# Two-layer attention and FFN kernel: head in eight weight parts and two gate halves, FFN gate products in halves, one search piece moved ahead

## Chip, cores and metric

The kernel runs on one core of one Trainium2 chip. The metric is the device time of one execution in microseconds (us), lower is better. All arithmetic is float32.

## The reference

Two layers over 16 sequences of 256 tokens, width 128. Each layer is x + attention(norm(x)) * silu(ffn(norm(x))).

```python
# layer 0
q, k, v = xn @ Wq.T, xn @ Wk.T, xn @ Wv.T           # 16 query heads of 8, one key and value head
s = softmax(q k.T / sqrt(8)) v
w = softmax(xn @ gW + gb); gated = top 3 of 15 of w  # the others 0
f = sum_e gated[e] * expert_e(xn) + shared(xn) + xn  # expert: gelu(x W1 + b1) W2 + b2, 256 wide
# layer 1
scores = q k.T / sqrt(8), causal; the 32 largest of a row kept; softmax; values; projection
p = top 2 of 8 of softmax(xn @ router); expert e adds mask * mean weight * swiglu_e(xn), 512 wide
```

## The kernel before

**The head** (lines 463 to 606) normalizes all 32 tiles of 128 tokens, turns them (line 589, ScalarE copies them out at line 487) and multiplies them by the router weights (line 596). ScalarE rounds the whole first FFN weight `raw` (128 x 4352) to `w1hi` (line 490), GpSimd forms the remainder `w1lo` (line 526). VectorE then makes the gates of layer 0 from the logits (lines 550 to 577): one chain of operations over all 32 tiles. TensorE turns the gates (line 602), ScalarE copies them over `raw` (line 502), SyncE writes them to DRAM (line 473). A barrier ends the head: nothing of the main part starts ahead of it.

**The main part** works on 8 chunks of 512 tokens. A chunk of layer 0 has FFN frames ("F", 34 tiles `t` of 128 hidden columns) and then attention frames ("X", 16 pairs of heads `u`); frames ("G") with layer 1's FFN follow after chunk 7. `plan()` (line 131) lists the frames, and every engine's program runs through the same list, so that the order on each engine is fixed when the kernel is built. Into the frames from chunk 1 on, layer 1's attention is woven: each frame has one search for the 32 largest scores, on VectorE.

In an F frame a tile is three matmuls (lines 800 to 802), a Gelu on ScalarE (line 1096) into one of six buffers `hb`, for 30 of the 34 tiles the product with the expert's gate on GpSimd (line 1617, `gate_tile`), and a matmul into the accumulator (line 809), which TensorE issues four tiles later. GpSimd has more in its queue there: the remainders of the q, k projections (`split_whole`, line 1628, and `split_parts`, line 1741), for which ScalarE's next projection waits (line 1196 or 1188, since both use the buffer `full`), and from chunk 1 on 8 indirect DMAs that scatter tokens of the chunk before (line 1692), one behind each of the tiles 18 to 25.

A search (line 1363) has 8 pieces: piece 0 finds the first eight maxima, piece 1 takes them out, pieces 2 to 7 find and take (lines 1345 and 1352) the further ones, 2 to 4 for the first half of the scores, 5 to 7 for the second. In between, `select` (line 1359 on VectorE) turns what was taken into numerators with one operation on two SBUF inputs. In the frames "X" GpSimd does that instead (line 1728).

At the start of a chunk's first X frame VectorE does the first `PIECES_X` pieces of that frame's search, then whatever of other work is `behind`, and only then the row maxima of the first pairs of heads (`max0`, line 1321, and `take_off`, line 1328). TensorE's scores (line 883) rotate through three banks of PSUM, so it can't run ahead of these maxima. The other pieces come one in a step, each behind the maxima of that step:

```python
for piece in range(PIECES_X):
    search(fr.n, piece)
done = PIECES_X
...
upto = max(done, -(-8 * (k + 1) // n_steps))
```

With 8 steps in the frame, piece 5 stands in step 5, behind the tenth pair of maxima.

Of the kernel before, what the change touches and what calls it, by code (L numbers as in the profile page):

```python
# [8 lines left out]
F32 = mybir.dt.float32  # L9
# [7 lines left out]
P = 128  # L17
# [68 lines left out]
POOL_SELECTS = "X"  # L86
POOL_SPREADS = ""

PIECES_X = 5

# [115 lines left out]
def build(nc, A, out):  # L206
# [5 lines left out]
    with ExitStack() as ctx:  # L212
# [160 lines left out]


        split = sem("split")
        up_done = sem("up_done")
        act_done = sem("act_done")
        gated = sem("gated")
# [81 lines left out]
                   (cols[:, :, :], A["cols1"]), (rw1[:, :], A["rw1"]), (b1[:, :], A["b1"]), (b2[:, :], A["b2"])]  # L460
        x_dram = A["x"].rearrange("(t p) d -> p t d", p=P)

        with nc.Block(no_gpsimd_drain=True) as blk:
            @blk.sync
            def _(sp):
# [10 lines left out]
            @blk.scalar  # L476
            def _(act):
                for dst, src in first_weights:
                    act.dma_start(dst, src).then_inc(first_in, 16)
                for dst, src in weights:  # L480
                    act.dma_start(dst, src).then_inc(w_in, 16)
                act.wait_ge(aggr, NT)
                act.wait_ge(consts, 1)
                nc.scalar.activation(std[:, :], mv[:, :, 1], ACT.Sqrt, bias=epsb[:, :]).then_inc(std_done, 1)
                for q in range(NCH):
                    act.wait_ge(mi_full, q + 1)
                    nc.scalar.activation(xT[:, q * CH:(q + 1) * CH], ps[:, q % 2, :], ACT.Copy
                                         ).then_inc(xt_ready, 1)
                act.wait_ge(stage_in[0], 16)
                nc.scalar.activation(w1hi[:, :], raw[:, :], ACT.Copy).then_inc(split, 1)  # L490
                act.wait_ge(first_in, 16 * len(first_weights))
                act.wait_ge(w_in, 16 * len(weights))
                nc.scalar.activation(ident16[:, :], ident[:, :], ACT.Copy)
                nc.scalar.activation(causal16[:, :], cst[:, :], ACT.Copy)
                for m in range(2):
                    nc.scalar.activation(cols_lo[:, m, :], cols[:, m, :], ACT.Copy, scale=parts[:, m:m + 1])
                act.wait_ge(lg_dif, 1)
                nc.scalar.activation(ex[:, :, :], dif[:, :, :], ACT.Exp).then_inc(lg_exp, 1)
                act.wait_ge(split, 2)
                for n in range(8):  # L500
                    act.wait_ge(turned, n + 1)
                    last = nc.scalar.activation(gT[:, n * 512:(n + 1) * 512], ps[0:16, n, :], ACT.Copy)
                last.then_inc(kept, 1)

            @blk.gpsimd
            def _(pool):
# [15 lines left out]
                nc.gpsimd.memset(top8[:, :, :, :, :], 0.0)  # L522
                nc.gpsimd.memset(lg[:, :, NE0:NE0 + 5], MASKED).then_inc(consts, 1)

                pool.wait_ge(split, 1)
                nc.gpsimd.tensor_tensor(w1lo[:, :], raw[:, :], w1hi[:, :].bitcast(F32), ALU.subtract
                                        ).then_inc(split, 1)

            @blk.vector
            def _(dve):  # L530
# [16 lines left out]
                dve.wait_ge(scored1, 1)  # L547
                dve.wait_ge(consts, 2)
                dve.wait_ge(first_in, 16 * len(first_weights))
                nc.vector.tensor_tensor(lg[:, :, 0:NE0],  # L550
                                        ps[:, 3, :].rearrange("p (t e) -> p t e", e=16)[:, :, 0:NE0],
                                        gb0[:, :].unsqueeze(1).broadcast_to([P, NT, NE0]), ALU.add
                                        ).then_inc(lg_ready, 1)
                dve.wait_ge(lg_ready, 1)
                for t in range(NT):
                    nc.vector.max(l8[:, t, :], lg[:, t, :]).then_inc(lg_max, 1)
                dve.wait_ge(lg_max, NT)
                nc.vector.tensor_tensor(dif[:, :, :], lg[:, :, 0:NE0],
                                        l8[:, :, 0:1].broadcast_to([P, NT, NE0]), ALU.subtract
                                        ).then_inc(lg_dif, 1)  # L560
                nc.vector.tensor_copy(rep[:, :, 0:3], l8[:, :, 0:3]).then_inc(lg_ready, 1)
                dve.wait_ge(lg_ready, 2)
                for t in range(NT):
                    nc.vector.match_replace(lt[:, t, :], rep[:, t, :], lg[:, t, :], TAKEN).then_inc(lg_taken, 1)
                dve.wait_ge(lg_exp, 1)
                nc.vector.reduce_sum(ws[:, :], ex[:, :, :], AX_X).then_inc(route, 1)
                dve.wait_ge(route, 1)
                nc.vector.reciprocal(rw[:, :], ws[:, :]).then_inc(route, 1)
                dve.wait_ge(route, 2)
                dve.wait_ge(lg_taken, NT)  # L570
                nc.vector.scalar_tensor_tensor(out=dif[:, :, :], in0=lt[:, :, 0:NE0], scalar=IS_TAKEN,
                                               in1=ex[:, :, :], op0=ALU.is_lt, op1=ALU.mult
                                               ).then_inc(route, 1)
                dve.wait_ge(route, 3)
                nc.vector.tensor_tensor(gates[:, :, 0:NE0], dif[:, :, :],
                                        rw[:, :].unsqueeze(2).broadcast_to([P, NT, NE0]), ALU.mult
                                        ).then_inc(route, 1)

            @blk.tensor
            def _(pe):  # L580
                pe.wait_ge(first_in, 16 * len(first_weights))
                for q in range(NCH + 2):
# [9 lines left out]
                    if q >= 2:  # L592

                        pe.wait_ge(xt_ready, q - 1)
                        for t in range((q - 2) * CT, (q - 1) * CT):
                            last = nc.tensor.matmul(ps[:, 3, t * 16:t * 16 + NE0], xT[:, t * P:(t + 1) * P],
                                                    gw0[:, :], start=True, stop=True)
                last.then_inc(scored1, 1)
                pe.wait_ge(route, 4)
                pe.wait_ge(consts, 2)  # L600
                for t in range(NT):
                    last = nc.tensor.transpose(ps[0:16, t // 4, (t % 4) * P:(t % 4 + 1) * P],
                                               gates[:, t, :], ident[:, :])
                    if t % 4 == 3:
                        last.then_inc(turned, 1)
# [133 lines left out]
        with nc.Block(no_gpsimd_drain=True) as blk:  # L739
# [1128 lines left out]
```

## Time and profile before

| | us |
|---|---|
| median of 3 runs | 1944.22 (1944.0 to 1948.9) |
| profiled execution, its own time | 1949.71 |
| its span, first to last instruction | 1947.6 |
| TensorE busy | 1598.7 (82%) |
| VectorE busy | 1426.6 (73%) |
| ScalarE busy | 1353.7 (70%) |
| GpSimd busy | 912.0 (47%) |
| mean granted TensorE clock | 0.904 of full |

The rows further below come from the same execution. A row of the timeline gives the start and the duration in us from the start of the span, the engine (PE TensorE, PEld its weight loads, DVE VectorE, ACT ScalarE, POOL GpSimd, SP SyncE), the line, the operation, what it writes and reads, the shapes, how often in a row (xN), and in brackets how long the engine was idle ahead of it and what ended that.

### The profile page before, as it was taken

The page shows a single profiled execution, that of the slowest core. Times are in us where ns is not written, and L with a number is a line of the kernel's source. Part 1 is how long each engine was busy: PE and PEld are TensorE (multiplying, and loading weights), DVE is VectorE, ACT ScalarE, POOL GpSimd, SP SyncE. Part 2 cuts the span into 40 slices and gives each one's busy share as a digit, 9 for nine tenths or more (in the row PEclk, how much of TensorE's full clock was granted, in tenths as well). Part 3 has the DMA queues.
Part 4 walks back from the last instruction along what each step waited for, and adds up shares of the span by engine and source line. Part 5 has one row for each costly group of instructions (what it writes and reads, how often), then busy time and mean ns, then how long its engine had stood idle before and what let it go on. Part 6 is the DMA issues. An engine that isn't in the chain of part 4 may idle for free.

```text
span 1947.6 us, 35797 instructions
## 1 busy us (share of the span) xinstructions
PE 1598.7 (82%) x11102; PEld 1052.2 (54%) x11102; DVE 1426.6 (73%) x6603; ACT 1353.7 (70%) x2652; POOL 912.0 (47%) x851
## 2 busy tenths in 40 slices
PE   4699998988998898898899899767989888897333
PEld 4455555655655655655565555554656566665222
DVE  5214879977987888887897887887867676769464
ACT  2356877876876887886787787536887778786433
POOL 2351742652562482381372365123554555555673
PEclk9999999999999999999999899857999999997555
DMA  4231121121130130220121112001222222210111
GB/s 160 56 129 34 54 94 29 51 102 24 41 118 18 40 114 12 50 100 32 40 66 76 29 51 102 5 12 55 77 71 66 76 66 77 72 61 29 37 47 30
DMA packets 42911, 116.89 MB, mean 60 GB/s; under 512 B 7426, under 2 KB 16403, under 8 KB 41939
## 3 DMA queue, kind: packets, MB, share of 16 engines
q1 hardware_dynamic: 27312, 74.87, 11.6%
q0 software_dynamic: 12928, 38.55, 6.2%
q8 instruction: 90, 1.47, 0.3%
q10 hardware_dynamic: 2482, 1.19, 0.2%
q14 instruction: 99, 0.80, 0.1%
HBM read 102.00 MB, written 46.66 MB: 76 GB/s over the span
## 4 chain that ended last, share of the span: by engine, by line
PE 38%; DVE 17%; ACT 15%; issue 13%; POOL 12%; DMA 0%; ACTq 0%; DVEq 0%; POOLq 0%
PE ps L821 6%; PE ps L809 6%; DVE xr L1352 5%; DVE top L1345 4%; DVE mx L1321 4%; ACT e L1138 4%; POOL w L1704 3%; POOL hb L1617 3%; PE ps L932 3%; PE ps L894 3%; PE ps L833 2%; PE ps L883 2%; PE ps L800 2%; POOL slots_x L1692 2%; PE ps L939 2%
## 5 line engine op out<-in xcount | busy, mean ns | idle before, releaser
L1617 POOL TENSOR_TENSOR hb<-hb,gate 128x512 f32<-128x512 f32 x240 | 309.5, 1299 | 235.3 <-ACT hb L1096 234.3
L1352 DVE MATCH_REPLACE8 xr<-top,xr 128x96 f32<-128x96 f32 (+6 forms) x1344 | 402.5, 307 | 0.0
L1345 DVE MAX8 top<-xr 128x8 f32<-128x96 f32 (+6 forms) x1344 | 355.8, 311 | 8.4 <-DVE att L1395 7.4
L809 PE MATMUL ps<-hb,w 128*128 128x512 f32 x544 | 280.6, 605 | 0.0
L1321 DVE TENSOR_REDUCE mx<-ps 128x2 f32<-128x512 f32 x256 | 164.1, 687 | 151.1 <-PE ps L883 147.2
L1741 POOL TENSOR_TENSOR q<-full,high 128x256 fp32r<-128x256 f32 x64 | 47.2, 737 | 417.8 <-ACT high L1193 414.1
L1359 DVE SCALAR_TENSOR_TENSOR e<-xr,e 128x448 f32<-128x448 f32 (+1 forms) x164 | 145.5, 887 | 123.7 <-ACT e L1138 120.8
L1096 ACT ACTIVATE hb<-ps,b 128x512 f32<-128x512 f32 x272 | 182.0, 683 | 55.8 <-PE ps L802 53.9
L903 PE MATMUL ps<-ident,e 128*128 128x128 f32 x768 | 134.6, 304 | 73.0 <-ACT pts L1159 54.0
L800 PE MATMUL ps<-xhi,w1hi 128*128 128x512 f32 x272 | 176.1, 648 | 16.7 <-ACT hb L1096 9.1
L1138 ACT ACTIVATE e<-ps,nm 128x32 f32<-128x32 f32 (+7 forms) x512 | 149.9, 386 | 7.8 <-DVE xr L1352 6.3
L903 PEld LDWEIGHTS ps<-ident,e 128*128 128x128 f32 x768 | 102.5, 157 | 87.6 <-ACT pts L1159 56.2
L1159 ACT ACTIVATE pts<-ps 128x512 f32<-128x512 f32 x192 | 114.4, 596 | 37.6 <-PE ps L903 36.5
L1152 ACT ACTIVATE hb<-ps 128x512 f32<-128x512 f32 x192 | 106.0, 598 | 42.1 <-PE ps L894 40.0
L1352 DVE MATCH_REPLACE8 xr<-top,ps 128x96 f32<-128x96 f32 (+6 forms) x448 | 135.0, 311 | 0.0
L883 PE MATMUL ps<-gate,q 128*128 128x512 f32 x256 | 116.0, 510 | 18.8 <-DVE mx L1321 8.3
L894 PE MATMUL ps<-q,gate 128*128 128x256 f32 x512 | 115.8, 333 | 18.2 <-DVE mx L1321 12.7
L1345 DVE MAX8 top<-ps 128x8 f32<-128x32 f32 (+7 forms) x512 | 118.9, 297 | 15.8 <-PE ps L853 9.7
L1728 POOL TENSOR_SCALAR xr<-xr 128x448 f32<-128x448 f32 (+1 forms) x28 | 36.5, 1302 | 171.9 <-DVE xr L1352 129.9
L821 PE MATMUL ps<-fs,w 128*128 128x512 f32 x192 | 100.0, 646 | 17.4 <-ACT hb L1103 10.4
L809 PEld LDWEIGHTS ps<-hb,w 128*128 128x128 f32 x544 | 99.1, 193 | 27.9 <-issue 11.2
L1119 ACT ACTIVATE qbd<-q,group 128x256 fp32r<-128x256 f32 x256 | 108.8, 502 | 4.8 <-POOL q L1741 4.2
(245 smaller groups left out, 3722.4 us busy)
## 6 DMA issues: line engine op xcount, KB each, us to landing
gate<-gates_t SPq DMA_DIRECT2D x120, 256.0 KB, 3.2
raw<-in_w_dram SPq DMA_DIRECT2D x1, 2176.0 KB, 14.2
w<-in_w_dram SPq DMA_DIRECT2D x1, 2176.0 KB, 17.0
xall<-in_x_dram SPq DMA_DIRECT2D x4, 512.0 KB, 6.9
out_dram<-xall SPq DMA_DIRECT2D x8, 256.0 KB, 2.3
slots_x<-g,idx POOLq DMA_INDIRECT x64, 2.6
w<-slots_y,slots POOLq DMA_INDIRECT x64
wq<-in_wq_dram ACTq DMA_DIRECT2D x2, 256.0 KB
```

The lines of the kernel that those rows point to most:

```text
L800: nc.tensor.matmul(o, w1hi[:, f], xhi[:, :], start=True, stop=False)
L809: nc.tensor.matmul(ACC, w2[:, t, :], hb[:, t % HB, :], start=(t == 0), stop=False).then_inc(down_done, 1)
L821: nc.tensor.matmul(ps[:, B_H0 + m, :], w_gu[j % 2][:, m * F1 + f * P:m * F1 + (f + 1) * P], x1f[j % 2], start=True, stop=True).then_inc(g1 ...
L883: nc.tensor.matmul(o.rearrange("p (g k) -> p g k", k=SEQ), q0[:, j, t:t + P], keys, start=True, stop=True).then_inc(scored0, 1)
L894: last = nc.tensor.matmul(o[:, kt * SEQ:(kt + 1) * SEQ], kg[g][:, t:t + P], q0[:, j, s * SEQ:(s + 1) * SEQ], start=True, stop=True)
L903: last = nc.tensor.transpose(PT[:, m * P:(m + 1) * P], e1[:, n2 % 3, m * P:(m + 1) * P], ident[:, :])
L1096: nc.scalar.activation(hb[:, t % HB, :], ps[:, B_H0 + t % 2, :], ACT.Gelu, bias=b1[:, t:t + 1]).then_inc(act_done, 1)
L1138: last = nc.scalar.activation(e1[:, n2 % 3, c0:c0 + w], S1[:, m, c0:c0 + w], ACT.Exp, bias=nm1[:, m, i:i + 1], scale=SCALE)
L1321: nc.vector.reduce_max(pair, ps[:, slot_at["M", h] % 3, :].rearrange("p (g k) -> p g k", k=SEQ), AX_X).then_inc(row_max, 1)
L1345: nc.vector.max(top, src).then_inc(top_found, 1)
L1352: nc.vector.match_replace(rest, top, src, TAKEN).then_inc(top_taken, 1)
L1617: nc.gpsimd.tensor_tensor(h, h, gate[:, e % 4, :], ALU.mult).then_inc(gated, 1)
```

## The change

Three edits. In the head ScalarE rounds the weight in eight parts of 544 columns, two behind each of its last four copies of turned tokens, and GpSimd forms each part's remainder as soon as that part is rounded; the gates are made in two halves of 16 tiles, the first from its own bank of logits when TensorE has scored 16 tiles. In the main part each product with a gate is two GpSimd instructions of 256 columns, of which the second signals. `PIECES_X` goes from 5 to 6.

```diff
-PIECES_X = 5
+PIECES_X = 6
...
+        W1_PARTS = 8
+        GATE_BANK = [0, 1, 3, 4, 5, 6, 7, 2]
+        def w1_part(n):
+            return slice(n * TILES0 * P // W1_PARTS, (n + 1) * TILES0 * P // W1_PARTS)
...
                     act.wait_ge(mi_full, q + 1)
                     nc.scalar.activation(xT[:, q * CH:(q + 1) * CH], ps[:, q % 2, :], ACT.Copy
                                          ).then_inc(xt_ready, 1)
-                act.wait_ge(stage_in[0], 16)
-                nc.scalar.activation(w1hi[:, :], raw[:, :], ACT.Copy).then_inc(split, 1)
+                    if q >= NCH - W1_PARTS // 2:
+                        act.wait_ge(stage_in[0], 16)
+                        for m in range(2):
+                            w = w1_part(2 * (q - NCH + W1_PARTS // 2) + m)
+                            nc.scalar.activation(w1hi[:, w], raw[:, w], ACT.Copy).then_inc(w1_rounded, 1)
...
-                act.wait_ge(lg_dif, 1)
-                nc.scalar.activation(ex[:, :, :], dif[:, :, :], ACT.Exp).then_inc(lg_exp, 1)
-                act.wait_ge(split, 2)
+                for half in range(2):
+                    h = slice(half * NT // 2, (half + 1) * NT // 2)
+                    act.wait_ge(lg_dif, half + 1)
+                    nc.scalar.activation(ex[:, h, :], dif[:, h, :], ACT.Exp).then_inc(lg_exp, 1)
+                act.wait_ge(split, W1_PARTS)
...
-                pool.wait_ge(split, 1)
-                nc.gpsimd.tensor_tensor(w1lo[:, :], raw[:, :], w1hi[:, :].bitcast(F32), ALU.subtract
-                                        ).then_inc(split, 1)
+                for n in range(W1_PARTS):
+                    pool.wait_ge(w1_rounded, n + 1)
+                    w = w1_part(n)
+                    nc.gpsimd.tensor_tensor(w1lo[:, w], raw[:, w], w1hi[:, w].bitcast(F32), ALU.subtract
+                                            ).then_inc(split, 1)
...
+                for half in range(2):
+                    n0, n1 = half * NT // 2, (half + 1) * NT // 2
+                    h = slice(n0, n1)
+                    dve.wait_ge(scored1, half + 1)
...
-                last.then_inc(scored1, 1)
-                pe.wait_ge(route, 4)
+                        if q - 1 in (NCH // 2, NCH):
+                            last.then_inc(scored1, 1)
...
                 for t in range(NT):
+                    if t % (NT // 2) == 0:
+                        pe.wait_ge(route, 4 * (t // (NT // 2)) + 4)
...
-                    nc.gpsimd.tensor_tensor(h, h, gate[:, e % 4, :], ALU.mult).then_inc(gated, 1)
+                    for half in range(2):
+                        part = slice(half * SEQ, (half + 1) * SEQ)
+                        last = nc.gpsimd.tensor_tensor(h[:, part], h[:, part], gate[:, e % 4, part], ALU.mult)
+                    last.then_inc(gated, 1)
```

VectorE's nine operations of the gates stand in the loop over `half` with the same order as before, each on 16 tiles instead of 32.

**ScalarE's program in the head.** Before (`xT` are the turned tokens, `w1hi` the rounded weight, `ex` the exponentials of the gates, `raw` at the end the turned gates):

```order
22 L487 ACTIVATE xT<-ps 128x512 x8
23 L490 ACTIVATE w1hi<-raw 128x4352
24 L493 ACTIVATE ident<-ident 128x128
25 L494 ACTIVATE causal<-cst 128x32
26 L496 ACTIVATE cols_lo<-cols,parts 128x4 x2
27 L498 ACT_TABLE_LOAD
28 L498 ACTIVATE ex<-dif 128x480
29 L502 ACTIVATE raw<-ps 16x512 x8
```

And now:

```order
22 L495 ACTIVATE xT<-ps 128x512 x5
23 L501 ACTIVATE w1hi<-raw 128x544 x2
24 L495 ACTIVATE xT<-ps 128x512
25 L501 ACTIVATE w1hi<-raw 128x544 x2
...
30 L504 ACTIVATE ident<-ident 128x128
31 L505 ACTIVATE causal<-cst 128x32
32 L507 ACTIVATE cols_lo<-cols,parts 128x4 x2
33 L511 ACT_TABLE_LOAD
34 L511 ACTIVATE ex<-dif 128x240 x2
```

The rounding moved in between the last copies of tokens; the two exponentials stand together, each with a wait of its own.

**VectorE's program where chunk 3's attention begins** (the row maxima `mx` are of layer 0, `top` and `xr` belong to the search, `rc` and `att` to an output of layer 1). Before, the entry and the first place behind it where a piece stands between maxima:

```order
728 L1345 MAX top<-xr 128x8 x2
729 L1352 MATCH_REPLACE xr<-top,xr 128x160
730 L1352 MATCH_REPLACE xr<-top,xr 128x224
731 L1393 RECIPROCAL rc<-ps 128x16
732 L1395 TENSOR_TENSOR att<-ps,rc 128x4x4x8
733 L1321 TENSOR_REDUCE mx<-ps 128x2 x6
...
741 L1321 TENSOR_REDUCE mx<-ps 128x2 x2
742 L1345 MAX top<-xr 128x8 x3
743 L1352 MATCH_REPLACE xr<-top,xr 128x64
744 L1352 MATCH_REPLACE xr<-top,xr 128x128
745 L1352 MATCH_REPLACE xr<-top,xr 128x192
746 L1321 TENSOR_REDUCE mx<-ps 128x2 x2
```

And now the same two places:

```order
735 L1366 MAX top<-xr 128x8 x2
736 L1373 MATCH_REPLACE xr<-top,xr 128x160
737 L1373 MATCH_REPLACE xr<-top,xr 128x224
738 L1366 MAX top<-xr 128x8 x3
739 L1373 MATCH_REPLACE xr<-top,xr 128x64
740 L1373 MATCH_REPLACE xr<-top,xr 128x128
741 L1373 MATCH_REPLACE xr<-top,xr 128x192
742 L1414 RECIPROCAL rc<-ps 128x16
743 L1416 TENSOR_TENSOR att<-ps,rc 128x4x4x8
744 L1342 TENSOR_REDUCE mx<-ps 128x2 x6
...
752 L1342 TENSOR_REDUCE mx<-ps 128x2 x4
```

One piece (three maxima and three replacements) stands ahead of the entry and no longer between the tenth and the eleventh pair of maxima. The same holds in chunks 1, 2 and 4 to 7; in those that are not 3 or 6 the piece has two of each.

## Rows read from the trace of the kernel before

**Rows 1.** The page, VectorE's select: count, busy us, mean ns | idle before, releaser.

```profile
L1359 DVE SCALAR_TENSOR_TENSOR e<-xr,e 128x448 f32<-128x448 f32 (+1 forms) x164 | 145.5, 887 | 123.7 <-ACT e L1138 120.8
```

**Rows 2.** The chain of work that ended last, whole run, shares of the span by line.

```profile
by line: issue 12.6%; PE ps L821 6.0%; PE ps L809 5.7%; DVE xr L1352 5.0%; DVE top L1345 4.5%; DVE mx L1321 3.8%; ACT e L1138 3.7%; POOL w L1704 3.1%; POOL hb L1617 2.9%; PE ps L932 2.6%; PE ps L894 2.5%; PE ps L833 2.5%; PE ps L883 2.2%; P
```

**Rows 3.** Timeline of the head: all engines.

```profile
29.25 0.60 ACT L487 ACTIVATE xT<-ps 128x512 f32<-128x512 f32 x1 [1.86 <-PE ps L589]
...
36.37 5.14 PE L596 MATMUL ps<-gw,xT 128*128 128x15 f32 x24
...
37.11 3.82 ACT L490 ACTIVATE w1hi<-raw 128x4352 fp32r<-128x4352 f32 x1
...
41.01 9.35 POOL L526 TENSOR_TENSOR w1lo<-raw,w1hi 128x4352 fp32r<-128x4352 f32 x1 [33.83 <-ACT w1hi L490]
...
42.24 2.67 DVE L556 MAX8 l<-lg 128x8 f32<-128x20 f32 x32
44.95 5.93 DVE L558 TENSOR_TENSOR dif<-lg,l 128x480 f32<-128x480 f32 x1
...
55.78 0.65 DVE L566 TENSOR_REDUCE ws<-ex 128x32 f32<-128x480 f32 x1
...
58.26 5.22 PE L602 MATMUL ps<-ident,pts 128*16 128x128 f32 x32 [16.75 <-DVE pts L575]
...
64.35 0.34 SPq L473 DMA_DIRECT2D gates_t<-raw  x1
```

**Rows 4.** Timeline of GpSimd in F frames of chunks 0 and 2.

```profile
99.84 4.98 POOL L1617 TENSOR_TENSOR hb<-hb,gate 128x512 f32<-128x512 f32 x4
...
392.41 0.73 POOL L1741 TENSOR_TENSOR q<-full,high 128x256 fp32r<-128x256 f32 x1
393.09 0.73 POOL L1741 TENSOR_TENSOR k<-full,high 128x256 fp32r<-128x256 f32 x1
393.78 1.66 POOL L1617 TENSOR_TENSOR hb<-hb,gate 128x512 f32<-128x512 f32 x1
```

**Rows 5.** Timeline of GpSimd and ScalarE, chunk 2: a queue of GpSimd's, begin and end.

```profile
377.10 1.27 POOL L1617 TENSOR_TENSOR hb<-hb,gate 128x512 f32<-128x512 f32 x1 [2.40 <-ACT hb L1096]
...
399.11 1.29 POOL L1628 TENSOR_TENSOR q<-full,high 128x512 fp32r<-128x512 f32 x1
...
400.50 0.69 ACT L1196 ACTIVATE full<-ps,parts 128x512 f32<-128x512 f32 x1 [1.78 <-POOL q L1628]
```

**Rows 6.** Timeline of VectorE and GpSimd, chunk 3: the operation with two SBUF inputs.

```profile
535.54 1.01 POOL L1692 DMA_INDIRECT slots_x<-g,idx  x1 [0.15 <-issue]
...
536.07 2.29 DVE L1359 SCALAR_TENSOR_TENSOR e<-xr,e 128x448 f32<-128x448 f32 x1
...
536.57 1.29 POOL L1617 TENSOR_TENSOR hb<-hb,gate 128x512 f32<-128x512 f32 x1
...
570.64 0.60 DVE L1359 SCALAR_TENSOR_TENSOR e<-xr,e 128x384 f32<-128x384 f32 x1
```

**Rows 7.** Timeline of VectorE: entries to attention, chunks 1, 2 and 3; one piece.

```profile
268.62 0.67 DVE L1345 MAX8 top<-xr 128x8 f32<-128x64 f32 x3
...
270.28 1.29 DVE L1321 TENSOR_REDUCE mx<-ps 128x2 f32<-128x512 f32 x2 [0.22 <-PE ps L883]
...
420.27 3.68 DVE L1321 TENSOR_REDUCE mx<-ps 128x2 f32<-128x512 f32 x6 [4.10 <-PE ps L883]
...
578.08 2.48 DVE L1321 TENSOR_REDUCE mx<-ps 128x2 f32<-128x512 f32 x4 [0.24 <-PE ps L883]
```

**Rows 8.** Timeline of VectorE, chunk 2: the eighth to eleventh pair of maxima.

```profile
432.99 1.29 DVE L1321 TENSOR_REDUCE mx<-ps 128x2 f32<-128x512 f32 x2 [0.28 <-PE ps L883]
...
435.71 1.31 DVE L1321 TENSOR_REDUCE mx<-ps 128x2 f32<-128x512 f32 x2 [1.43 <-PE ps L883]
...
437.90 1.29 DVE L1321 TENSOR_REDUCE mx<-ps 128x2 f32<-128x512 f32 x2 [0.49 <-PE ps L883]
...
440.62 1.29 DVE L1321 TENSOR_REDUCE mx<-ps 128x2 f32<-128x512 f32 x2 [0.25 <-PE ps L883]
```

More of the change, by code:

```diff
@@ L375, in build @@
         split = sem("split")
+        w1_rounded = sem("w1_rounded")
         up_done = sem("up_done")
@@ L554, in _ @@
[L554 to L577, printed above, removed]
+                for half in range(2):
+                    n0, n1 = half * NT // 2, (half + 1) * NT // 2
+                    h = slice(n0, n1)
+                    dve.wait_ge(scored1, half + 1)
+                    nc.vector.tensor_tensor(lg[:, h, 0:NE0],
+                                            ps[:, 3 - half, 0:NT // 2 * 16].rearrange("p (t e) -> p t e", e=16)[:, :, 0:NE0],
+                                            gb0[:, :].unsqueeze(1).broadcast_to([P, NT // 2, NE0]), ALU.add
+                                            ).then_inc(lg_ready, 1)
+                    dve.wait_ge(lg_ready, 2 * half + 1)
+                    for t in range(n0, n1):
+                        nc.vector.max(l8[:, t, :], lg[:, t, :]).then_inc(lg_max, 1)
+                    dve.wait_ge(lg_max, n1)
+                    nc.vector.tensor_tensor(dif[:, h, :], lg[:, h, 0:NE0],
+                                            l8[:, h, 0:1].broadcast_to([P, NT // 2, NE0]), ALU.subtract
+                                            ).then_inc(lg_dif, 1)
+                    nc.vector.tensor_copy(rep[:, h, 0:3], l8[:, h, 0:3]).then_inc(lg_ready, 1)
+                    dve.wait_ge(lg_ready, 2 * half + 2)
+                    for t in range(n0, n1):
+                        nc.vector.match_replace(lt[:, t, :], rep[:, t, :], lg[:, t, :], TAKEN).then_inc(lg_taken, 1)
+                    dve.wait_ge(lg_exp, half + 1)
+                    nc.vector.reduce_sum(ws[:, h], ex[:, h, :], AX_X).then_inc(route, 1)
+                    dve.wait_ge(route, 4 * half + 1)
+                    nc.vector.reciprocal(rw[:, h], ws[:, h]).then_inc(route, 1)
+                    dve.wait_ge(route, 4 * half + 2)
+                    dve.wait_ge(lg_taken, n1)
+                    nc.vector.scalar_tensor_tensor(out=dif[:, h, :], in0=lt[:, h, 0:NE0], scalar=IS_TAKEN,
+                                                   in1=ex[:, h, :], op0=ALU.is_lt, op1=ALU.mult
+                                                   ).then_inc(route, 1)
+                    dve.wait_ge(route, 4 * half + 3)
+                    nc.vector.tensor_tensor(gates[:, h, 0:NE0], dif[:, h, :],
+                                            rw[:, h].unsqueeze(2).broadcast_to([P, NT // 2, NE0]), ALU.mult
+                                            ).then_inc(route, 1)
@@ L595, in _ @@
                         for t in range((q - 2) * CT, (q - 1) * CT):
-                            last = nc.tensor.matmul(ps[:, 3, t * 16:t * 16 + NE0], xT[:, t * P:(t + 1) * P],
+                            half, m = divmod(t, NT // 2)
+                            last = nc.tensor.matmul(ps[:, 3 - half, m * 16:m * 16 + NE0], xT[:, t * P:(t + 1) * P],
                                                     gw0[:, :], start=True, stop=True)
-                last.then_inc(scored1, 1)
-                pe.wait_ge(route, 4)
+                        if q - 1 in (NCH // 2, NCH):
+                            last.then_inc(scored1, 1)
                 pe.wait_ge(consts, 2)
                 for t in range(NT):
-                    last = nc.tensor.transpose(ps[0:16, t // 4, (t % 4) * P:(t % 4 + 1) * P],
+                    if t % (NT // 2) == 0:
+                        pe.wait_ge(route, 4 * (t // (NT // 2)) + 4)
+                    last = nc.tensor.transpose(ps[0:16, GATE_BANK[t // 4], (t % 4) * P:(t % 4 + 1) * P],
                                                gates[:, t, :], ident[:, :])
```

7 lines of the change are left out of this document (1 added, 6 removed).

## Prediction

> **What bounds the kernel now.** I read the page first, then the chain of work that ended last, whole and by stretches of some 50 to 100 us, then the timeline at the three places that the change touches. The profiled execution took 1949.71 us with a span of 1947.6, 2.1 less; the median of the runs is 1944.22, 0.3% below. The terms below are differences inside that span, and I put their sum on the median. About 0.3%, or 5.8 us, is what a measurement of this kernel can tell from no change.
>
> The chain belongs to no single engine [rows 2]. The reader is to see two things in it: GpSimd's products with gates (L1617) are on it with 2.9% of the span, 56.5 us, or 44 products of 1.28 us, though GpSimd is busy only half the time; and VectorE's first row maxima (L1321) are on it with 3.8%. By stretches the products stand in the FFN frames of chunks 1, 2, 4, 5 and 7, while in chunks 3 and 6 it is VectorE's search that leads to the entry to attention.
>
> **The head.** It is one chain that ends in the write of the gates at 64.35 [rows 3]: router products until 41.51, maxima 2.67, the subtraction L558 that takes 5.93 where others of its size take 0.65, then replacements and gates until 58.2, turns 5.22. The 5.93 end at 50.9, half a microsecond after GpSimd's long remainder (41.01 to 50.36), so that subtraction waited for GpSimd for some 5.3 us.
>
> After the change the rounding is 8 parts. A part of 544 columns costs ScalarE about 3.82 / 8 + 0.1 = 0.6 us; a copy and two parts are 1.8 us, and the copies come 2.45 us apart, so TensorE and the copies lose nothing. GpSimd starts at about 30.5, behind the first part (29.25 + 0.60 + 0.6). A part costs it 9.35 / 8 + 0.14 = 1.3 us, with the 0.14 worked out below; eight end at about 41. The first half of the gates has its logits at 33.2, when TensorE's sixth round of products ends. VectorE takes it at 33.3: 0.4 for the bias, 1.34 for 16 maxima, subtraction and copy 0.6 with at most 1.3 of waiting for GpSimd each, replacements 2.4; it ends at 38 to 41. ScalarE's exponential can't run until its copies, parts and table load are done, 38.4 + 0.8 + 1.3 = 40.5. Gates of the first half at about 42.5. The second half then starts at once, its logits being there since 41.5, and GpSimd is out of the way: 0.4 + 1.34 + 0.4 + 0.2 + 2.4 + 0.4 + 0.35 + 0.4 + 0.4 with 0.3 of latencies, 6.6 us, until 49.1. Half the turns 2.6, the last copy 0.7: the write goes at about 52.5 instead of 64.35. **Minus 11.8 us**, at most 12.8; if VectorE got no turn at all among GpSimd's parts until 41, its replacements would follow then and the gain would be 9. The barrier passes all of it on.
>
> **The products in halves.** The removed form costs GpSimd (4.98 - 1.28) / 3 = 1.24 us in a row of four; two operations of 256 columns follow each other after 0.68 and 0.69, so a pair costs 1.38 [rows 4]: 0.14 more. 240 products take 34 us more of GpSimd, and most of it lies in its idle time. But a stretch that stands on the chain grows by what its members grow. Chunk 2 shows it: GpSimd had been idle 2.40 us at 377.10, from there on it had a full queue of 7 products, 7 scatters, 3 whole remainders and a pair, and the last remainder, at 399.11, released ScalarE, which had waited 1.78 us for it [rows 5]. That is 7 x 0.14 = 1.0 us at this place; it is the same in chunks 4, 5 and 7, and more in chunk 1. Over the run I take the chain's 44 products: **plus 6.2 us**. The lower end is that only the queues of seven in five chunks count, 4.9. The upper end is a pair that restarts as if after a wait, 0.27 more: 0.41 x 44 = 18.
>
> **VectorE's waits for GpSimd.** A select takes 0.60 us undisturbed, and at 536.07 one took 2.29 [rows 6]. The 164 selects took 145.5 us [rows 1], so such waits make 145.5 - 164 x 0.60 = 47 us, but VectorE has idle time behind most. On the chain I count 8.0 us of them, where its stretches and the long operations meet: 2.6 in each of chunks 3 and 6, of which 536.07 is 1.7, and 1.4 in chunks 2 and 4 together and again in 5 and 7. If a product is two holds, a select that comes during the first half may pass between them, and one that comes during the second waits 0.14 longer than before. The 1.7 of 536.07 are another case: it came while a scatter was under way (535.54 to 536.55), and still the product at 536.57 went ahead of it [rows 6]. VectorE's place in the queue was not kept, and a second half may overtake it as the product did. I take **minus 1.0 us**, between minus 4.8 and plus 1.
>
> The Trainium skill (SBUF — State Buffer, Who interferes with whom) says that whichever of the two engines issues first holds the shared pair for its whole instruction and the other fully blocks. By that alone a waiting select would be let in at the end of the instruction under way, and halves would nearly halve its wait. The rows disagree at 536.07, where two instructions passed; I let the measurement decide and make the rule a rival.
>
> **PIECES_X.** The piece that moves has 1.44 us at the most (268.62 to 270.06, the entry's 270.28 less its 0.22 of waiting [rows 7]). What it removes: in the first attention frame the piece stood between the tenth and the eleventh pair of maxima. Those are 2.72 us apart with it, and the eighth and the ninth, without any piece, also 2.72 [rows 8]; the chain there goes over one maximum, scores, values and scores again, not over the piece. So nothing is won. What it adds: VectorE reaches the entry 1.4 us later. In chunk 2 it had been idle for 4.10 us ahead of the first maximum, which covers it, and in chunks 4, 5 and 7 longer than the piece too [rows 7]. In chunks 1 and 3 the idle time was 0.22 and 0.24, in chunk 6 as in 3, and the five maxima that follow are on the chain. There it costs 1.2 + 1.4 + 1.4: **plus 4.0 us**. Zero is the lower end, if later idle time of VectorE in the frame takes it up.
>
> **Sum:** -11.8 + 6.2 - 1.0 + 4.0 = -2.6 us, 1941.6 us, 0.13% below the median.
>
> **Rivals.**
> A. *The forecast*: the head's gain is mostly given back by GpSimd's queues and three late entries. 1941.6, itself between 1936 and 1947.
> B. *Halves let VectorE in.* Waits on the chain fall to some 0.35 each, 3.2 of 8.0 us, and only the queues of seven grow: -11.8 + 4.9 - 4.8 + 4.0 = -7.7, 1936.5; with later idle time taking up half of the entries, 1934.5. For it: at 393.78 a product took 1.66, 0.4 more, because VectorE passed ahead of it although GpSimd's queue was full [rows 4]. Against it: 536.07. The skill's rule (SBUF — State Buffer, same section) is this case.
> C. *VectorE cuts in between the halves, at GpSimd's cost; slower.* In the queues of chunks 1, 2, 4, 5 and 7 a pair takes 0.4 us more than one product, from the 0.38 that the product at 393.78 lost, or from a restart of 0.27. With 44 x 0.41 = 18 the sum is -11.8 + 18 + 4 = +10, 1954.5. It decides from 0.18 us per product on ((11.8 - 4.0) / 44), and is slower by over 0.3% from 0.31 on. Against it: the pairs of 256 columns in rows 4 have no gap.
> D. *The head doesn't overlap as written*: VectorE's first subtraction waits until GpSimd is through with all eight parts; the head gains 9 instead of 11.8. Sum +0.2, 1944.4.
>
> **How the numbers follow.** Chances: A 0.52, B 0.27, C 0.08, D 0.13. Of A's range the part below 1938.4 holds 0.08. Faster by over 0.3%: 0.27 + 0.08 = 0.35. Within: 0.44 + 0.13 = 0.57. Slower: 0.08. The likeliest is A, 1941.6. The range 1934 to 1948.5 takes in B, A and D and leaves out C and the outer tails.
>
> **What would show it.** Head: write of the gates at 51.5 to 55 instead of 64.35, GpSimd's eighth part done by 42, VectorE's two subtractions under 2 us each. Halves: GpSimd's busy time up by some 34 us, ScalarE's waits for remainders (L1196 and L1188 before) a microsecond longer in chunks 2, 4, 5, 7, and those chunks' FFN frames longer by about 1. Piece: 2.72 between the tenth and the eleventh pair in chunk 2 still, VectorE's idle time ahead of the first maximum 1.3 shorter in chunks 2, 4, 5 and 7, and the FFN part of chunks 3 and 6 longer by 1.4. I am wrong if the chunks' lengths from chunk 1 to 7 together do not grow by 6 to 12 us: if they stay as they were, the chain's products or entries were covered after all; if they shrink, selects got in.

## The result, and the profile after

The changed kernel takes 1952.63 us (median of 20 runs, 1946.04 to 1954.96) where the kernel before took 1944.22 (median of 20, 1939.66 to 1948.90) in the same comparison: a ratio of 1.0035 [1.0028, 1.0043], 6.8 us or 0.35% slower. The profiled execution of after took 1951.71 with a span of 1949.9. The profiled one of before lay 5.5 us above its median, so the two spans differ by only 2.3 us. I read single places in them; where I compare whole stretches, I say against which run.

The page of after, the totals by engine (busy us, share of the span, instructions) and the two groups that answer to the products of before and to [rows 1]:

```profile
PE 1599.4 (82%) x11102; PEld 1048.2 (54%) x11102; DVE 1401.8 (72%) x6610; ACT 1353.6 (69%) x2660; POOL 949.6 (49%) x1098
...
L1640 POOL TENSOR_TENSOR hb<-hb,gate 128x256 f32<-128x256 f32 x480 | 347.2, 749 | 214.2 <-ACT hb L1117 210.7
...
L1380 DVE SCALAR_TENSOR_TENSOR e<-xr,e 128x448 f32<-128x448 f32 (+1 forms) x164 | 122.4, 746 | 144.2 <-ACT e L1159 141.3
```

Two things are to be seen. GpSimd's products take 347.2 us where they took 309.5: 37.7 / 240 = 0.157 us more for each product. In chunk 0, where VectorE has no select yet, it is 0.14 (42.2 us for 30 products against 37.9), so 0.14 is the second instruction; that the rest is VectorE passing between the halves is a guess. And VectorE's selects got what the rival B wanted for them: 122.4 instead of 145.5 us [rows 1], 23 us less. But the idle time ahead of them, put down to ScalarE's exponential, rose from 120.8 to 141.3 us, by 20.5. The selects end sooner and VectorE waits for ScalarE instead. How much of the 23 us reaches the end was not measured by itself; the cost of the halves below is what is left after it.

The head, timeline of after (start, us, engine, line, instruction, idle before and its releaser), which answers to [rows 3]:

```profile
30.73 7.81 POOL L541 TENSOR_TENSOR w1lo<-raw,w1hi 128x544 fp32r<-128x544 f32 x6 [23.56 <-ACT w1hi L501]
...
31.96 5.37 DVE L560 TENSOR_SCALAR ot<-xall,mv,rstd 128x128 f32<-128x128 f32 x4 [1.34 <-PE ps L607]
...
37.38 1.11 PE L607 MATMUL ps<-ident,ot 128*128 128x128 f32 x4 [1.49 <-DVE ot L560]
...
42.21 0.40 ACT L511 ACTIVATE ex<-dif 128x240 f32<-128x240 f32 x1
...
43.37 0.41 DVE L589 SCALAR_TENSOR_TENSOR dif<-lt,ex 128x240 f32<-128x240 f32 x1
43.81 0.41 DVE L593 TENSOR_TENSOR pts<-dif,rw 128x240 f32<-128x240 f32 x1
...
50.08 0.41 DVE L593 TENSOR_TENSOR pts<-dif,rw 128x240 f32<-128x240 f32 x1
...
54.49 0.34 SPq L481 DMA_DIRECT2D gates_t<-raw  x1
```

The gates are written at 54.49 instead of 64.35, 9.9 us sooner. New is the second line: VectorE's last four normalizations take 5.37 us beside GpSimd's first parts. GpSimd's long remainder stood behind them before.

ScalarE's waits (view of waits: who waits for whom, us in total, times, the longest). In after:

```profile
ACT full L1217 <- POOL q L1652: 21.3, 12, 2.4
...
ACT full L1209 <- POOL q L1652: 14.2, 6, 5.6
```

and the same view of the kernel before, whose one instance at 400.50 is in [rows 5]:

```profile
ACT full L1196 <- POOL q L1628: 15.3, 10, 1.8
...
ACT full L1188 <- POOL q L1628: 10.8, 6, 4.8
```

These are waits for GpSimd's whole remainders, which stand in its queue among products and scatters. They grew from 26.1 to 35.5 us, by 9.4. TensorE hardly waits for the products themselves: its weight loads for the matmul into the accumulator waited 1.4 us for them in all, where it had been 0.7.

### The profile page after: what moved, and what is told of

Same layout as the page of the kernel before. It is cut to its first block, busy times and chain, and to the rows that moved or that the text cites. A ratio compares the mean times of both kernels' runs of the same rounds, so it can differ in the third digit from the quotient of the medians.

```text
span 1949.9 us, 36060 instructions
## 1 busy us (share of the span) xinstructions
PE 1599.4 (82%) x11102; PEld 1048.2 (54%) x11102; DVE 1401.8 (72%) x6610; ACT 1353.6 (69%) x2660; POOL 949.6 (49%) x1098
## 4 chain that ended last, share of the span: by engine, by line
PE 33%; POOL 17%; DVE 16%; ACT 15%; issue 15%; DMA 0%; ACTq 0%; DVEq 0%; POOLq 0%
PE ps L842 6%; POOL hb L1640 6%; DVE xr L1373 5%; PE ps L830 4%; DVE top L1366 4%; DVE mx L1342 4%; ACT e L1159 4%; POOL w L1728 3%; PE ps L854 3%; POOL slots_x L1716 2%; PE ps L915 2%; PE ps L904 2%; PE ps L953 2%; POOL q L1652 2%; ACT full L1209 2%
## 5 line engine op out<-in xcount | busy, mean ns | idle before, releaser
L1640 POOL TENSOR_TENSOR hb<-hb,gate 128x256 f32<-128x256 f32 x480 | 347.2, 749 | 214.2 <-ACT hb L1117 210.7
L1380 DVE SCALAR_TENSOR_TENSOR e<-xr,e 128x448 f32<-128x448 f32 (+1 forms) x164 | 122.4, 746 | 144.2 <-ACT e L1159 141.3
L1180 ACT ACTIVATE pts<-ps 128x512 f32<-128x512 f32 x192 | 114.4, 596 | 37.7 <-PE ps L924 36.9
L939 PEld LDWEIGHTS ps<-pts,vx 128*32 128x32 f32 x3584 | 65.2, 119 | 89.5 <-issue 71.8
L1414 DVE RECIPROCAL rc<-ps 128x16 f32<-128x16 f32 x64 | 16.3, 254 | 134.5 <-PE ps L960 134.5
```

Of the source, the lines that this page charges most:

```text
L1380: nc.vector.scalar_tensor_tensor(out=e, in0=spaced(xr[:, n2 % 3, :], first, step, count, width), scalar=IS_TAKEN, in1=e, op0=ALU.is_lt, op ...
L1640: last = nc.gpsimd.tensor_tensor(h[:, part], h[:, part], gate[:, e % 4, part], ALU.mult)
```

## The experiments

Each kernel was timed in five rounds against the kernel before on the same chip. Microseconds are the ratio less 1, times the median of before there (1947.34, 1948.89 and 1944.36 in the three sets).

| kernel | against before | us |
|---|---|---|
| head alone | 0.9944 [0.9931, 0.9957] | -10.9 |
| halves alone | 1.0084 [1.0067, 1.0101] | +16.4 |
| PIECES_X = 6 alone | 1.0021 [1.0007, 1.0034] | +4.1 |
| head and PIECES_X = 6, whole products | 0.9972 [0.9959, 0.9985] | -5.5 |
| one-column memset ahead of each product | 1.0033 [1.0020, 1.0046] | +6.4 |
| quarters | 1.0177 [1.0161, 1.0193] | +34.5 |
| halves, tiles 18 to 27 only | 1.0059 [1.0036, 1.0081] | +11.5 |
| halves, the other tiles only | 1.0015 [1.0006, 1.0025] | +2.9 |
| whole remainders first | 0.9949 [0.9936, 0.9961] | -9.9 |
| whole remainders first, halves | 0.9999 [0.9983, 1.0015] | -0.2 |
| head, parts held back | 0.9964 [0.9951, 0.9977] | -7.0 |
| head, parts held back, whole remainders first | 0.9891 [0.9877, 0.9905] | -21.2 |

**Parts of the change.** The first four kernels are the change taken apart. Head alone is the changed kernel with

```
-PIECES_X = 6
+PIECES_X = 5
...
-                    for half in range(2):
-                        part = slice(half * SEQ, (half + 1) * SEQ)
-                        last = nc.gpsimd.tensor_tensor(h[:, part], h[:, part], gate[:, e % 4, part], ALU.mult)
-                    last.then_inc(gated, 1)
+                    nc.gpsimd.tensor_tensor(h, h, gate[:, e % 4, :], ALU.mult).then_inc(gated, 1)
```

and the other three are made of the same lines.

> The head's edits alone. Measured in the changed kernel's trace: the gates are written 9.9 us earlier. Theory 1 (the halves cost some 12 us, the piece some 4): this kernel is 9 to 10 us faster than before, ratio 0.995. Theory 2 (the piece costs 10, the halves 6): the same here. Theory 3 (the head's gain is taken back later, whatever the other edits do): less than 5 us faster.

> The products in halves alone. Theory 1: 10 to 14 us slower than before, with the FFN parts of chunks 1 to 7 longer by 1.5 to 2 us each. Theory 2: 5 to 7 us slower. Theory 3: within 3 us.

> Six search pieces ahead of the entry, alone. Theory 1: 3 to 4.5 us slower, by the late entries of chunks 1, 3 and 6. Theory 2: about 10 us slower. Theory 3: within 2 us.

> The changed kernel with whole products: head and six pieces. Theory 1: 5 to 6 us faster than before (-9.9 + 4). Theory 2: no change. Theory 3: 0 to 3 us slower.

The first theory holds: the head gives 10.9 us and keeps them, the piece costs 4.1, and the halves cost 16.4 alone. With the other two parts in place, the changed kernel (1.0035) stands 0.63% above the one with whole products (0.9972): 12.3 us. The parts sum to -10.9 + 16.4 + 4.1 = +9.6 against the +6.8 measured, inside their intervals. The head's gain is not taken back later, and the piece costs little, though its interval is wide (1.4 to 6.6 us).

That nothing is won in the attention frame shows in the timeline of VectorE with the piece alone, chunk 2, the eighth to the eleventh pair of maxima, as in [rows 8]:

```profile
432.95 1.29 DVE L1321 TENSOR_REDUCE mx<-ps 128x2 f32<-128x512 f32 x2 [0.59 <-PE ps L883]
434.91 1.29 DVE L1321 TENSOR_REDUCE mx<-ps 128x2 f32<-128x512 f32 x2 [0.28 <-PE ps L883]
437.63 1.32 DVE L1321 TENSOR_REDUCE mx<-ps 128x2 f32<-128x512 f32 x2 [1.43 <-PE ps L883]
439.84 1.29 DVE L1321 TENSOR_REDUCE mx<-ps 128x2 f32<-128x512 f32 x2 [0.50 <-PE ps L883]
442.56 1.29 DVE L1321 TENSOR_REDUCE mx<-ps 128x2 f32<-128x512 f32 x2 [1.43 <-PE ps L883]
```

The rows are pairs seven to eleven; the tenth stands at 439.84, the eleventh at 442.56, 2.72 apart though the piece between them is gone.

Where the piece costs shows in chunk 3. ScalarE's copy of the chunk's FFN output (L1272) opens the attention part; the first maximum came 0.41 us behind it before (578.08 in [rows 7]) and comes 1.77 behind it with the piece alone, 1.36 later. First the copy before, then the copy with the piece alone, and then two rows of that kernel's chain that ended last, on which the moved piece (`top`, from 579.75) leads to the maximum (`mx`):

```profile
577.67 0.60 ACT L1272 ACTIVATE fs<-ps 128x512 f32<-128x512 f32 x1 [3.33 <-PE ps L1040]
...
580.08 0.60 ACT L1272 ACTIVATE fs<-ps 128x512 f32<-128x512 f32 x1 [3.33 <-PE ps L1040]
...
579.75 0.58 DVE top L1345 x3
...
581.85 0.70 DVE mx L1321
```

Chunk 6 shows the same 0.41 and 1.77, and chunk 1 lost 0.8. In chunks 2, 4, 5 and 7 VectorE's idle time ahead of the first maximum took the piece up: 1.1 to 1.2 us less of it.

**Where the halves cost.** All of them against the kernel before. The one with the memset adds time without cutting a product:

```
+        spare = sb("spare", [P, 2 * NE0])
...
+                    nc.gpsimd.memset(spare[:, t - T_SH:t - T_SH + 1], 0.0)
                     nc.gpsimd.tensor_tensor(h, h, gate[:, e % 4, :], ALU.mult).then_inc(gated, 1)
```

> The kernel before, with one memset of one column ahead of each of GpSimd's 240 products with gates, and the products whole: GpSimd gets about the same extra time per product as from halves (0.14 us and more), but the product itself offers VectorE no opening. Halves alone cost 16.3 us. Theory T (what costs is the time that GpSimd needs longer, wherever it is waited for): +10 to +20 us. Theory V (VectorE passes between the halves and stretches the pair by 0.4 us): here no such passage, +2 to +7 us. GpSimd's busy total: up by under 35 us in both; by T the last remainder of a queue releases ScalarE a microsecond later, as with halves.

It doesn't decide. The page of this kernel has

```profile
L1618 POOL MEMSET spare<- 128x1 f32 x240 | 24.1, 101 | 230.6 <-ACT hb L1097 230.5
```

but the 0.10 us overlap with their neighbours: in its timeline a memset starts at 346.42, the product at 346.47, so each pushes the product by 0.05, not by 0.14. The measured +6.4 [3.9, 9.0] lies in the range that was set for theory V and below the one for theory T, but T's range took 0.14 a product; with 0.05 T gives 16.4 x 0.05 / 0.157, some 5 us, and that fits as well. It does show that GpSimd's time costs even where no product is open to VectorE.

Quarters, and halves for some tiles only, are

```
+                    N = 4
+                    for m in range(N):
+                        part = slice(m * 2 * SEQ // N, (m + 1) * 2 * SEQ // N)
+                        last = nc.gpsimd.tensor_tensor(h[:, part], h[:, part], gate[:, e % 4, part], ALU.mult)
+                    last.then_inc(gated, 1)
```

with `N = 2 if 18 <= t < 28 else 1` and `N = 2 if not 18 <= t < 28 else 1` for the two others.

> The kernel before, with each product with gates in four instructions of 128 columns. Theory T: three extra instructions of 0.14 us where halves have one, so about three times the 16.3 us, +40 to +55 us. Theory V: VectorE passes once per product at the most as often as before, since it has no more selects than with halves, so the cost grows by the queues alone, +20 to +30 us.

> The kernel before, with halves for the ten products (hidden tiles 18 to 27) of each chunk that stand among the scatters and whole remainders, 80 of 240. If the cost comes from GpSimd's full queues (what my sum counted at 4.9 us, and what ends at ScalarE's wait for the last remainder), this holds most of the 16.3 us: +9 to +14. If it comes from products all over the frame by an equal share, a third of it: +5.

> The kernel before, with halves for the other 160 of the 240 products (hidden tiles 4 to 17 and 28 to 33). By queues alone +2 to +7 us; by an equal share of all products +11 us. Together with the kernel that halves the ten inside the queues it should make up the 16.3 us of all halves, if the two parts add up; a sum far below 16 says that both parts delay one and the same wait only once in a chunk, or that something decides by a threshold (TensorE's granted clock in the stretch behind the queue).

This is the experiment that tells. 80 of the 240 products, those among the scatters and whole remainders, hold +11.5 us; the 160 others +2.9, and the two make up 14.4 of the 16.4. GpSimd's busy total is 924.8 us with the 80 cut and 938.2 with the 160, against 912.0. So inside the queue 12.8 us of GpSimd cost 11.5, nearly one for one, and outside 26.2 us cost 2.9, one for nine. ScalarE's waits agree. With the 80 cut:

```profile
ACT full L1196 <- POOL q L1632: 21.8, 12, 2.5
...
ACT full L1188 <- POOL q L1632: 14.0, 6, 5.6
```

and with the 160 cut:

```profile
ACT full L1196 <- POOL q L1632: 15.3, 10, 1.8
...
ACT full L1188 <- POOL q L1632: 11.1, 6, 4.8
```

The 80 lengthen these waits from 26.1 to 35.8 us, as in the full change; the 160 leave them at 26.4. GpSimd pays 0.16 us for each product cut in both, so VectorE passing between halves doesn't make the difference; the selects even fall further with the 80 cut, to 126.8 us, than with the 160, 138.4. The profiled run with the 160 cut took 1960.3 us, 8 above its median, so its span says nothing here.

Quarters came out between the two expectations, +34.5. The waits rose there to 47.8 us, by 21.7:

```profile
ACT full L1196 <- POOL q L1632: 32.2, 14, 2.8
...
ACT full L1188 <- POOL q L1632: 15.6, 6, 6.8
```

The price is not three times that of halves (49), but twice. Here TensorE's loads do wait for products, 9.1 us against 0.7. The selects fell to 120.4 us in all, hardly below the 122.4 of halves.

**The remainders taken out from behind.** If the lateness of the whole remainders is what costs, then moving them must gain, without any other change. They are put ahead of their step's product and scatter:

```
+                        ahead = fr.kind == "F" and 18 <= t < 28
+                        if ahead:
+                            for name in fr.has(k):
+                                if name[0] in ("q0", "k0"):
+                                    split_whole(name)
                         if fr.kind == "F":
                             if t >= T_SH:
                                 gate_tile(c, t)
...
-                            if name[0] in ("q0", "k0"):
+                            if name[0] in ("q0", "k0") and not ahead:
                                 split_whole(name)
```

> The kernel before, with GpSimd's whole remainders (L1628) of hidden tiles 18 to 27 ahead of that step's product with gates and scatter instead of behind them; products whole. By the theory of the queue (ScalarE's waits for these remainders, 1.1 to 4.8 us each in the kernel before, are on the path, and each remainder stands behind a product of 1.28 and a scatter of 1.0 us that it need not wait for): the waits fall by up to 2.3 us each, two or three in a chunk; but the products come 1.2 us later and TensorE waits for them instead, so -15 to 0 us. If the waits are off the path: within 3 us of the kernel before.

> The same order with all products in halves. Halves alone cost 16.3 us, of which the queues carry most (11.5 us for the 80 products in them, 3 for the 160 others). If what they cost is the last remainder's lateness, halves cost 5 us or less on top of the kernel with remainders first. If it is every product's own lateness (TensorE's second product waits for it), they still cost 12 to 16 us on top of it.

The order alone gives 9.9 us, and the waits for whole q remainders fall from 26.1 to 7.7:

```profile
ACT full L1188 <- POOL q L1628: 4.1, 2, 2.7
...
ACT full L1196 <- POOL q L1628: 3.6, 2, 1.8
```

With 2.7 us at two k remainders instead, that is some 16 us less of waiting for 10 us of time: the products are later now, and part of the gain goes there. Halves in this order cost 0.9999 less 0.9949, 9.7 us with some 4 to either side: more than the 5 that I expected at the most, and neither clearly below the 16.4 nor outside the 12 to 16 of the other theory, that every product's own lateness counts. The waits show why it can't be the remainders alone. With whole products and the remainders first:

```profile
ACT full L1196 <- POOL k L1741: 2.7, 2, 1.3
...
PEld ps L809 <- POOL hb L1617: 1.4, 6, 0.3
...
ACT gate L1269 <- POOL hb L1617: 0.8, 5, 0.2
```

and with halves in the same order:

```profile
PEld ps L809 <- POOL hb L1619: 7.1, 15, 1.1
...
ACT full L1196 <- POOL q L1631: 6.4, 2, 3.2
ACT full L1196 <- POOL k L1744: 5.7, 4, 2.2
...
ACT full L1188 <- POOL q L1631: 5.0, 2, 3.5
...
ACT gate L1269 <- POOL hb L1619: 4.9, 6, 1.4
```

A remainder still stands behind the halved products of the steps before its own: the waits for remainders are 6.7 us more than with whole products. And the products, which now stand behind the remainders, are late themselves: TensorE's weight loads (PEld) wait 5.7 us more for them, and ScalarE's copies at the entry to attention (L1269) 4.1 more. In the old order the halves had added 0.7 us to each of these two. So each order has its own late members, and the lateness of the whole queue counts, not only the one product and scatter ahead of a remainder. How the 9.7 us split over them stays open: the profiled run of the halves was the fastest of its twelve (1934.85) and no slower than that of the whole products (1936.31), so its rows don't show the 9.7.

**The head's last 2 us.** The parts are held back until VectorE's last normalization:

```
+                pool.wait_ge(xn_ready, NT)
                 for n in range(W1_PARTS):
                     pool.wait_ge(w1_rounded, n + 1)
```

> The kernel with the head of the change alone (-10.9 us), and GpSimd's eight parts of the weights held back until VectorE's last normalization. In the head of the change the last four normalizations took 5.37 us beside GpSimd's parts, 1.3 us each instead of 0.3, and everything behind them moved by 1.9 us. If that was contention, they take 1.1 us again, TensorE's last router products stand at 36.4 instead of 38.3, and the gates are written 1 to 2 us earlier than 54.49: -11.5 to -13 us. If GpSimd's later end (43 to 44 instead of 42.4) only moves the collision on to VectorE's maxima and subtraction: no gain over -10.9.

The contention goes and nothing is won. In its timeline:

```profile
32.02 1.11 DVE L561 TENSOR_SCALAR ot<-xall,mv,rstd 128x128 f32<-128x128 f32 x4 [1.34 <-PE ps L608]
...
33.21 10.72 POOL L542 TENSOR_TENSOR w1lo<-raw,w1hi 128x544 fp32r<-128x544 f32 x8 [26.05 <-ACT w1hi L501]
...
40.60 0.40 ACT L511 ACTIVATE ex<-dif 128x240 f32<-128x240 f32 x1
...
41.76 0.99 DVE L590 SCALAR_TENSOR_TENSOR dif<-lt,ex 128x240 f32<-128x240 f32 x1
...
42.79 1.42 DVE L594 TENSOR_TENSOR pts<-dif,rw 128x240 f32<-128x240 f32 x1
...
54.81 0.34 SPq L481 DMA_DIRECT2D gates_t<-raw  x1
```

The normalizations take 1.11 again and the exponential stands at 40.60, where I had it. But the parts now run until 43.9, and VectorE's select and gates, 0.41 each in after, take 0.99 and 1.42 beside them. The write stays at 54.8. The time, -7.0 [-9.5, -4.5], is no better than the -10.9 of the head alone.

**A version that beats both.** Head with the parts held back, whole products, five pieces, and the remainders first:

> The two before this together, whole products: a version that may beat both kernels. If the parts add up: the head's -11 to -13 and what the order of the remainders gives, -13 to -28 us. If the order gives nothing, it equals the head alone.

0.9891 [0.9877, 0.9905], 21.2 us faster than the kernel before and 1.4% faster than the change. The gain is more than the -7.0 and -9.9 together, by 4 us, which their intervals of some 2.5 us each allow. The head without the wait for the normalizations, with remainders first, wasn't tried.

## Why the prediction was wrong

I forecast 1941.6 in a range up to 1948.5; by the ratio the change stands at 1951.0, and the median is 1952.63. Term by term:

- **Head, -11.8: -10.9 measured**, 9.9 in the trace. The collision of VectorE with GpSimd's first parts was not in the working. It moved ScalarE's last parts, and so the exponential, to 42.21 where I had 40.5, and the first half's gates were ready at 44.2, not 42.5. With the parts held back another collision took its place and the gates were ready at 44.2 again. Turns and last copy took 3.9 us from 50.54 instead of 3.3.
- **PIECES_X, +4.0: +4.1 measured.** The spacing of 2.72 us is there again without the piece, so nothing was won. With the piece alone the entries of chunks 1, 3 and 6 came 0.8, 1.4 and 1.4 us later behind their FFN output, where I had 1.2, 1.4 and 1.4. The measured size has an interval of 2.6 to either side, so its agreement to 0.1 is chance.
- **VectorE's waits, -1.0.** Less 164 x 0.60, the selects' waits fell from 47 to 24 us, nearly by half. The Trainium skill (SBUF — State Buffer, Who interferes with whom) has the engine that comes second wait for the whole instruction of the other, which by my working would nearly halve the wait; for halves the trace agrees. Cut in four they are still 22, so a shorter hold is not the whole of it. Whether the -1.0 on the chain was right can't be told, since the time turned into waiting for ScalarE's exponentials and the chain itself moved. Rival B had this mechanism right; no run shows its -4.8, and the halves cost 12.3 net of whatever it gave.
- **Halves, +6.2: 12.3 in place, 16.4 alone.** This is the step that failed, and with it the sum and the range. The price per product was nearly right, 0.157 against 0.14. The count was wrong: "the chain's 44 products". I took the products on the chain of the kernel before as the ones that can delay the end. But that chain is one path, and the halves lengthen others that were close to it, until the chain moves onto them. 12.3 / 0.157 is 78 products' worth; the 80 of tiles 18 to 27 carry most of it, the 160 others a little. I had the right place, the queue of chunk 2, but counted seven products in five chunks, 35, as a lower end. ScalarE's waits for these remainders grew by 9.4 us in all; they stand in chunks 3 and 6 too, 2.7 and 2.8 us before and 3.7 each now.

The chain of after shows the move. Its products' share doubled, from 2.9% [rows 2] to 6.1%, or 119 us, which is 82 products of 1.45:

```profile
by line: issue 14.9%; PE ps L842 6.2%; POOL hb L1640 6.1%; DVE xr L1373 4.6%; PE ps L830 4.4%; DVE top L1366 4.1%; DVE mx L1342 3.9%; ACT e L1159 3.7%; POOL w L1728 3.1%; PE ps L854 2.6%; POOL slots_x L1716 2.4%; PE ps L915 2.1%; PE ps L904
```

In chunk 3's FFN frame, where I had put VectorE's search, these are the chains of before (475 to 577) and of after (467 to 571):

```profile
by line: DVE xr L1352 18.0%; issue 13.0%; DVE top L1345 13.0%; PE ps L809 10.9%; PE ps L800 3.6%; ACT e L1138 3.0%; PE ps L802 2.7%; PE ps L801 2.7%; PE ps L903 2.5%; PE ps L939 2.4%; PE ps L963 2.3%; DVE e L1359 2.0%; PE ps L918 1.8%; PE p
...
by line: issue 12.9%; PE ps L830 9.1%; DVE xr L1373 8.6%; POOL hb L1640 7.4%; DVE top L1366 6.8%; POOL slots_x L1716 4.6%; PE ps L821 4.1%; ACT e L1159 3.8%; POOL q L1652 3.7%; PE ps L823 3.4%; PE ps L822 3.3%; PE ps L960 3.2%; ACT full L12
```

Products, scatters and a whole remainder have displaced half of the search's share there (31.0% to 15.4%), and a third of it in chunk 6.

Rival C was slower by nearly this much, and its deciding point, 0.18 us per product, rested on the same 44. Its mechanism is not what happened: a pair costs 0.157 us more, not 0.4.

My test, that the chunks' lengths from 1 to 7 grow by 6 to 12 us, was too weak. The FFN frames of these seven chunks, each from its first Gelu to the copy of the chunk's output and rounded to whole us, sum to 705 us in the profiled run of before and 715 in after: 10 us, where my terms had put 9.2 (6.2 - 1.0 + 4.0). But that run of before was 5.5 us above its median, so the comparison is too kind to the change. With the halves alone they sum to 721, each of the seven frames longer than before by 1 to 3 us, also in chunks 3 and 6. Against whole products with everything else as in the change, the sum is 706 and 715, 9 us for the halves (the view of windows: stretch, its length, busy us of PE, PEld, DVE, ACT and POOL, granted clock, DMA share, GB/s; chunk 4's frame and the sum). First whole products:

```profile
624.00:724.00 100.00, 90.89 (x598) 56.66 (x596) 85.78 (x436) 84.34 (x159) 60.23 (x55) 1.00 0.24 82
...
sum 706.00, PE 642.83 PEld 401.54 DVE 592.97 ACT 579.84 POOL 418.97; mean PE 91.83 PEld 57.36 DVE 84.71 ACT 82.83 POOL 59.85
```

and after:

```profile
624.00:728.00 104.00, 93.87 (x598) 58.44 (x597) 84.18 (x436) 84.39 (x158) 64.87 (x85) 0.97 0.25 80
...
sum 715.00, PE 649.52 PEld 402.45 DVE 563.46 ACT 578.80 POOL 453.36; mean PE 92.79 PEld 57.49 DVE 80.49 ACT 82.69 POOL 64.77
```

The sum of 9 stands against the 5.2 net that I had given the halves and VectorE's waits. GpSimd is busy 34.4 us more in these frames and VectorE 29.5 less, and PE, at the same work, 6.7 more. The two spans differ by more, 13.7 us; some 5 of it lie behind chunk 7's FFN, where no product is cut, so they are not the halves' price.

**What stays open.** In the kernel with the halves alone the waits grew by 8.3 us (21.3 and 13.1 in its trace), and the outer products cost 2.9, which makes 11.2; the 16.4 measured, with 3.3 to either side, are 5 more. In chunk 4 the frame is 4 us longer in after, with a granted clock of 0.97 instead of 1.00; one such place is 709 to 713, behind a wait of ScalarE of 2.37 us:

```profile
707.15 0.69 ACT L1217 ACTIVATE full<-ps,parts 128x512 f32<-128x512 f32 x1 [2.37 <-POOL q L1652]
...
710.03 0.63 PE L822 MATMUL ps<-xhi,w1lo 128*128 128x512 f32 x1
...
710.88 1.91 PE L830 MATMUL ps<-hb,w 128*128 128x512 f32 x2
```

The window of 709 to 713 has a granted clock of 0.59, so it ran mostly at the lower of the two levels, 1.2 GHz, and the same matmuls take 0.39 and 1.02 with whole products, at 1.00. TensorE had been busy 7.66 of the 9 us ahead of it, against 7.90 there. Such stretches shift between frames. Over all runs the mean granted clock is 0.904 in the changed kernel and 0.905 with whole products in their place; with the 80 products cut it is 0.906, as in the kernel before beside it, so the 11.5 us there come without a lower clock. With the halves alone it is 0.906 where the kernel before had 0.910, so the clock may hold a part of the 16.4; that is not shown.

## What to carry to other kernels

What one more instruction on an engine costs is not read from that engine's share of the chain of waits, but from the queues in which others' inputs stand behind it: count every instruction between the queue's last idle time and the released wait, in every frame that has one. Ask of such a queue first whether what others wait for must stand behind what nobody waits for; here the order was worth 9.9 us, nearly as much as the whole head. And a chain is of one kernel: where a change lengthens a path beside it, read the chain again before you trust a count from the old one. Operations that end sooner on an engine that then waits for another need not shorten anything; here 23 us less of selects were followed by 20.5 us more of waiting.

## What the runs showed of the hardware

- Four subtract-and-multiply operations of 128x128 f32 on VectorE took 5.37 us while GpSimd ran its two-input operations of 544 columns, and 1.11 without. The first row is in after, the second in the kernel with the parts held back. The Trainium skill (SBUF — State Buffer, Who interferes with whom) has the two engines share one port pair that locks the other out; the rows agree, each of the four taking about one part's 1.3 us (5.37 / 4 and 7.81 / 6).
- Cutting a GpSimd operation in two costs 0.14 to 0.16 us a cut: 1.29 whole, 1.45 as two (347.2 / 240), 1.76 as four (422.7 / 240). A memset of one column in front, 0.10 us long, delays the next operation by only 0.05.
- A single profiled span can't weigh an edit of 0.3%: runs of one kernel lie up to 18 us apart. In the twelve runs with halves and remainders first, 1934.85 us came at a mean granted clock of 0.913 and 1952.85 at 0.905, but the clock does not explain such a scatter in every kernel: in the same comparison the kernel before took 1939.76 us at 0.900 and 1948.75 at 0.909.
